# Two expert stages of a gated cross-attention kernel run in two token passes, one half-unit of lag on the down products, neighbouring work moved beside them

## The chip, the cores and the metric

The kernel runs on one core of a Trainium2 chip. The metric is device microseconds of that core from launch to end, the median of the runs given. A run that is profiled is one execution more, with a time of its own; its span, from the first to the last instruction, is a little shorter than its time.

The engines are named as the profile names them: PE (TensorE matmul), PEld (its weight loads), DVE (VectorE), ACT (ScalarE), POOL (GpSimd), SP (SyncE, which only issues transfers here). Each takes its own instructions in order and waits on semaphores that the others raise.

## What is computed

Four residual steps on 8 batches of 100 tokens of width 128: cross-attention over 1444 context rows, a mixture of 64 experts, a second cross-attention, a mixture of 8 experts. The reference, cut to what matters:

```python
x = x + tanh(g_xattn[0]) * L0_xattn(layernorm(x), ctx, ctx, ...)   # 16 heads of 8, softmax over 1444 keys, mask
x = x + tanh(g_ffn[0]) * L0_ffn(layernorm(x), ...)
#   route: sigmoid scores of 64 experts, the best 4 of 8 groups, the best 8 experts, weights normalised;
#   an expert takes its first 128 tokens in token order
#   h = silu(xe @ w1.T) * (xe @ w3.T);  out = sum over the experts of weight * (h @ w2.T);  + a shared expert
x = x + tanh(g_xattn[1]) * L1_xattn(layernorm(x), ctx, ctx, ctxb, ...)  # values times a gate made of ctxb
x = x + tanh(g_ffn[1]) * L1_ffn(layernorm(x), ...)
#   softmax over 8 experts of width 352, the best 2;  y = sum of weight * (silu(x@gate) * (x@up)) @ down
```

## The kernel before

**Order of the stages.** Everything is written out by hand for each engine: attention 0, experts 0, attention 1, experts 1, and between them openings that belong to the next stage. Semaphores are the only order between engines.

**Attention** (`attention(l)`). For each batch, 12 slots of 121 keys. A slot is four score products into two `ps` banks (L1157, in layer 0 a mask product L1161 after it), four exponentials on ACT (L845), and 32 products with the values into `po` (L1178). Beside them run, for the batches ahead, the key products (L1092, then `khi` on ACT at L855 and `klo` on DVE at L414), the value products (L1105, copied by ACT at L869, two POOL operations in layer 1 at L712 and L716), and the row maxima: "quads" of four products into the four `pm` banks (L1127), each reduced by two DVE instructions (L427 in layer 1).

**Before the first scores of layer 1** stand the output of the experts, the layer norm, the queries, the keys and values of batch 0, the keys of batch 1 and all 12 quads of batch 0.

**Layer norm** (`layer_norm`). DVE takes mean and variance, ACT a square root (`root`, with its own activation table), DVE corrects it by one Newton step. For experts it is done in two parts, batches 0 to 5 (part a) during the last batch of attention and 6 and 7 (part b) after it. Routing follows the same parts; in layer 0 the ranks of the tokens (L1342) and the transposed weights (L1321) come after both parts, go to memory (`scratch`, L1456) and return as rows spread over 64 partitions each (L1443).

**Experts** (`experts(l)`). All 800 tokens stay on the chip as `x_hi` and `x_lo`; the weights stream. A unit is 128 hidden rows, two experts of layer 0: 33 units (32 and the shared expert), in layer 1 22. A unit handles both token halves (v = 0, 1; 400 tokens each) with one load of its weights `wts`, split once into `w_hi` (ACT, L921) and `w_lo` (DVE, L531). Per half, in the names that the prediction uses:

- G and U: gate and up products, three matmuls each (L1266), into `ps` and `pm` banks;
- silu on ACT (L929);
- P: the product of silu and up on DVE (L543), which writes `tu` (shown by the profile as `vaug`);
- W: the product with the routing weights `wb` on POOL (L769), which writes `hw` (shown as `tmpf` or `t`);
- D: the down product on PE (L1284), accumulated over all units.

PE runs the four products of unit u + 1 and then the two D of unit u, so that P and W of a half have a whole unit in which to finish. S below is the split on DVE (L531).

Of the kernel before, what the change touches and what calls it, by code (L numbers as in the profile page):

```python
# [27 lines left out]
F32 = mybir.dt.float32  # L28
F32R = mybir.dt.float32r
BF16 = mybir.dt.bfloat16  # L30
U8 = mybir.dt.uint8
ALU = mybir.AluOpType
# [17 lines left out]
EPS = 1e-5  # L50
TOK = B * S
# [11 lines left out]
ROUTE_ROWS = [128 // F0 * UNITS0, E1]  # L63
SPREADS = 2
RING = 4
# [33 lines left out]
PARTS = {"a": (0, 6), "b": (6, 8)}  # L99

TURN_SLOT, LOGITS_SLOT = 4, 6
# [6 lines left out]
def experts_of(u):  # L108

    lo = 128 * u  # L110
    e = lo // I1
    cut = min(I1 * (e + 1) - lo, 128)
    return [(0, cut, e), (cut, 128, e + 1)] if cut < 128 else [(0, 64, e), (64, 128, e)]


def landed(n, slot, ring, each):
# [21 lines left out]
def flamingo(nc, a, out, scratch):  # L138
    with ExitStack() as ctx:
# [77 lines left out]
        q_f32 = [t2[:, 0:HALF], tmpf[:, 2 * HALF:3 * HALF]]  # L217

# [91 lines left out]
        def _(dve):  # L310
# [95 lines left out]
            def attention(l):  # L406
# [1158 lines left out]
```

## Time and profile before

| | |
|---|---|
| median of 2 runs | 1029.94 us (1029.39 to 1030.49) |
| the profiled execution's own time | 1022.25 us |
| its span | 1020.5 us |
| PE, PEld busy | 912.5 us (89%), 614.4 us (60%) |
| DVE busy | 666.4 us (65%) |
| ACT busy | 527.0 us (52%) |
| POOL busy | 279.6 us (27%) |
| chain that ended last | PE 80%, DVE 9%, ACT 6%, DMA 2%, issue 2% |
| mean granted clock | 0.909 of 2.4 GHz |

How to read it: the shares are means over very different stages. In the attention and in the loops over units PE is busy nearly all the time; between them lie stretches in which PE waits, and in which the granted clock of PE goes to half. The chain of waits, read by stretch, tells which engine ends last in each.

### The profile page before, as it was taken

The page shows a single profiled execution, that of the slowest core. Times are in us where ns is not written, and L with a number is a line of the kernel's source. Part 1 is how long each engine was busy: PE and PEld are TensorE (multiplying, and loading weights), DVE is VectorE, ACT ScalarE, POOL GpSimd, SP SyncE. Part 2 cuts the span into 40 slices and gives each one's busy share as a digit, 9 for nine tenths or more (in the row PEclk, how much of TensorE's full clock was granted, in tenths as well). Part 3 has the DMA queues.
Part 4 walks back from the last instruction along what each step waited for, and adds up shares of the span by engine and source line. Part 5 has one row for each costly group of instructions (what it writes and reads, how often), then busy time and mean ns, then how long its engine had stood idle before and what let it go on. Part 6 is the DMA issues. An engine that isn't in the chain of part 4 may idle for free.

```text
span 1020.5 us, 24023 instructions
## 1 busy us (share of the span) xinstructions
PE 912.5 (89%) x9702; PEld 614.4 (60%) x9702; DVE 666.4 (65%) x1312; ACT 527.0 (52%) x1104; POOL 279.6 (27%) x274
## 2 busy tenths in 40 slices
PE   4789899999999988589997769999999999877997
PEld 2246565666656665568885325566666566645885
DVE  8867777677777736645454886778778777215553
ACT  4126465655656576224333115677677676663442
POOL 3500211212112000056665420421322331002664
PEclk9559899999999999689999656999999999787999
DMA  6920504134140310065851640414504503103552
GB/s 190 209 48 3 117 26 94 42 78 116 33 90 19 72 33 3 10 183 176 228 175 53 165 88 1 114 35 89 118 31 89 118 19 72 33 2 90 171 173 78
DMA packets 32794, 88.89 MB, mean 87 GB/s; under 512 B 7118, under 2 KB 16011, under 8 KB 32684
## 3 DMA queue, kind: packets, MB, share of 16 engines
q1 hardware_dynamic: 32684, 87.37, 33.6%
q8 instruction: 76, 1.25, 0.5%
q14 instruction: 34, 0.28, 0.1%
HBM read 47.35 MB, written 0.65 MB: 47 GB/s over the span
## 4 chain that ended last, share of the span: by engine, by line
PE 80%; DVE 9%; ACT 6%; DMA 2%; issue 2%; POOL 0%; SPq 0%; POOLq 0%; DVEq 0%; ACTq 0%
PE ps L1157 21%; PE po L1178 16%; PE pm L1127 9%; PE pm L1284 7%; PE ps L1266 6%; PE pm L1266 5%; ACT probs L845 5%; PE ps L1161 4%; PE pc L1092 4%; PE pc L1105 4%; DVE mx_part L427 3%; DVE junk L430 2%; PE pc L1193 1%; DMA wb<-routing 1%; DMA ctxT<-in_ctxT 1%
## 5 line engine op out<-in xcount | busy, mean ns | idle before, releaser
L845 ACT ACTIVATE probs<-ps 121x400 f32<-121x400 f32 (+1 forms) x768 | 357.4, 503 | 210.8 <-PE ps L1161 125.7
L1157 PE MATMUL ps<-qst,kst 128*121 128x400 f32 (+3 forms) x768 | 319.4, 461 | 31.0 <-ACT probs L845 30.1
L427 DVE TENSOR_REDUCE mx_part<-pm 100x2 f32<-100x964 f32 x192 | 213.5, 1158 | 63.9 <-PE pm L1127 63.9
L1157 PEld LDWEIGHTS ps<-qst,kst 128*121 128x121 f32 (+3 forms) x768 | 141.8, 189 | 147.7 <-ACT probs L845 93.3
L1178 PE MATMUL po<-probs,vaug 121*32 121x100 f32 x6144 | 179.2, 259 | 1.5 <-ACT probs L845 1.5
L430 DVE CUSTOM_DVE_ANT_0 junk<-pm,negq 100x964 bf16<-100x964 f32 x128 | 143.6, 1158 | 52.8 <-PE pm L1127 52.5
L1178 PEld LDWEIGHTS po<-probs,vaug 121*32 121x32 f32 x6144 | 135.2, 113 | 55.4 <-ACT probs L845 32.3
L1127 PE MATMUL pm<-khi,qbd 32*100 32x482 f32 x768 | 131.4, 487 | 22.5 <-DVE mx_part L427 11.0
L769 POOL TENSOR_TENSOR tmpf<-vaug,wb 128x400 f32<-128x400 f32 x55 | 61.2, 1113 | 207.3 <-DMA wb<-routing 137.8
L543 DVE TENSOR_TENSOR vaug<-pm,tmpf 128x400 f32<-128x400 f32 x110 | 62.6, 574 | 82.1 <-PE pm L1266 67.2
L1161 PE MATMUL ps<-negT,ident_b 121*121 121x276 bf16 (+1 forms) x384 | 112.8, 294 | 0.0
L929 ACT ACTIVATE tmpf<-ps 128x400 f32<-128x400 f32 x110 | 55.3, 505 | 98.9 <-PE ps L1266 98.9
L1127 PEld LDWEIGHTS pm<-khi,qbd 32*100 32x100 f32 x768 | 47.5, 173 | 89.5 <-issue 33.0
L1266 PE MATMUL ps<-qsel,qst 128*128 128x400 f32 x330 | 98.9, 410 | 0.9 <-DVE qst L531 0.9
L434 DVE CUSTOM_DVE_ANT_0 junk<-pm,negq 100x482 bf16<-100x482 f32 x128 | 76.7, 655 | 23.8 <-PE pm L1127 23.8
L712 POOL TENSOR_TENSOR vaug<-vraw,early 121x512 f32<-121x512 f32 x24 | 26.9, 1120 | 221.3 <-ACT vraw L869 217.0
L1266 PE MATMUL pm<-qsel,qst 128*128 128x400 f32 x330 | 81.4, 356 | 0.0
L696 POOL TENSOR_TENSOR qst<-qsel,early 96x400 fp32r<-96x400 f32 x64 | 52.7, 854 | 87.1 <-PE po L1178 70.4
L1266 PEld LDWEIGHTS ps<-qsel,qst 128*128 128x128 f32 x330 | 64.6, 200 | 17.0 <-issue 1.4
L712 POOL TENSOR_TENSOR vraw<-vraw,late 121x512 f32<-121x512 f32 x24 | 26.6, 1108 | 175.2 <-ACT vraw L869 174.4
L1266 PEld LDWEIGHTS pm<-qsel,qst 128*128 128x128 f32 x330 | 64.3, 199 | 0.1
L769 POOL TENSOR_TENSOR t<-vaug,wb 128x400 f32<-128x400 f32 x55 | 62.2, 1131 | 0.6 <-PE pm L1284 0.6
(199 smaller groups left out, 833.3 us busy)
## 6 DMA issues: line engine op xcount, KB each, us to landing
kst<-khi SPq DMA_DIRECT2D x128, 180.5 KB, 3.8
wb<-routing SPq DMA_DIRECT2D x102, 200.0 KB, 3.6
ctxT<-in_ctxT SPq DMA_DIRECT2D x16, 722.0 KB, 4.4
kst<-klo SPq DMA_DIRECT2D x64, 180.5 KB, 3.9
wts<-in_experts SPq DMA_DIRECT2D x55, 192.0 KB, 2.6
qsel<-qhi SPq DMA_DIRECT2D x16, 100.0 KB, 2.3
kst<-kst SPq DMA_DIRECT2D x7, 180.5 KB, 3.7
wb<-routing SPq DMA_DIRECT2D x4, 300.0 KB, 3.5
```

Source lines behind the costliest of these rows:

```text
L427: ins = nc.vector.tensor_reduce(parts[:, 2 * i:2 * i + 2, j, x], bank, AX, ALU.max)
L430: ins = nc.vector.tensor_tensor_reduce(junk[:, i], bank, mask, 1.0, -3e38, ALU.add, ALU.max, parts[:, x + i, j, 0:1])
L434: ins = nc.vector.tensor_tensor_reduce(junk[:, i, g % 2, :], pm[0:S, g, 0:MAX_W], negq[:, NK - MAX_W:NK], 1.0, -3e38, ALU.add, ALU.max, pa ...
L543: nc.vector.tensor_tensor(tu[v], pm[:, 2 + v, 0:HALF], sg[v], ALU.mult)\
L769: nc.gpsimd.tensor_tensor(hw[v], tu[v], wb[slot][:, v * HALF:(v + 1) * HALF], ALU.mult).then_inc(m["weighted"], 1)
L845: nc.scalar.activation(probs[t % 2][0:r, g * GQ:(g + 1) * GQ], ps[0:r, n % 2, 0:GQ], ACT.Exp, scale=SCALE).then_inc(s["probs_ready"], 1)
L1127: mm = nc.tensor.matmul(pm[0:S, bank, 0:MAX_W], qbd[b % 2][rows, j * S:(j + 1) * S], khi[b % 2][rows, lo:lo + MAX_W], start=True, stop=Tru ...
L1157: mm = nc.tensor.matmul(ps[0:r, n % 2, 0:GQ], kst[b % 2][0:rows, g, t * KEY_TILE:t * KEY_TILE + r], qst[b % 2][0:rows, g * GQ:(g + 1) * GQ ...
L1161: mm = nc.tensor.matmul(ps[0:r, n % 2, 0:GQ].rearrange("p (j q) -> p j q", q=S)[:, :, MASK_ROWS:S], ident_b[0:r, 0:r], negT[0:r, t, MASK_R ...
L1178: mm = nc.tensor.matmul(po[32 * j:32 * j + 32, g * S:(g + 1) * S], vaug[b % 2][0:r, t, 9 * h:9 * h + 32], probs[t % 2][0:r, h * S:(h + 1) ...
L1266: mm = nc.tensor.matmul(dst, w, x, start=(k == 0), stop=(k == 2))
L1284: nc.tensor.matmul(pm[:, v, 0:HALF], wts[slot][:, 2, :], hw[v], start=False, stop=False, skip_group_check=True).then_inc(m["down_done"], 1)
```

## The change

Experts now run in two passes over the units, first for batches 0 to 3 (half a), then for 4 to 7 (half b): 66 half-units in layer 0 and 44 in layer 1, numbered n. The weights are loaded and split for each half-unit. In each, PE issues G and U of half-unit n and then D of half-unit n - 1 (`LAG = 1`). Rings: 7 weight tiles, 3 split tiles, 5 tiles `wb` of one half, 3 `hw`.

Beside the half-units stand fixed positions for other work. In the first pass: the output of the last batch of attention (n = 0 to 2), the layer norm (n = 3, 4), transposes, logits and routing of half b (n = 7 to 20). In the second pass of layer 0: the output, layer norm and queries of half a (n = 36 to 46), the six key chunks and six value chunks of batches 0 and 1 of layer 1 (n = 30 to 50), and 4 of the 12 quads of batch 0 (8 pairs, n = 49 to 63). Half a is normalised and routed wholly within the last batch of attention; half b of layer 0's expert output and the queries from it move into batch 0 of attention 1. The square root on ACT is replaced by a bit-shift seed and three Newton steps on DVE (`inverse_roots`). The diff, cut to what the prediction speaks of:

```diff
-ROUTE_ROWS = [128 // F0 * UNITS0, E1]
-RING = 4
+W_RING, SPLIT_RING, WB_RING, H_RING = 7, 3, 5, 3
+LAG = 1
-PARTS = {"a": (0, 6), "b": (6, 8)}
+PARTS = {"a": (0, HB), "b": (HB, B)}
+STATS_AT, NORM_AT, TURN_AT, SPLIT_AT, LOGITS_AT, ROUTER_AT = 3, 4, 7, 8, 9, 10
+ROUTE_AT, RANKS_AT = [11, 11], 18
+ACROSS_AT = [20, 16]
+EARLY_K = [UNITS0 - 3, UNITS0 - 2, UNITS0 - 1, UNITS0 + 1, UNITS0 + 2, UNITS0 + 4]
+EARLY_V = [UNITS0, UNITS0 + 3, UNITS0 + 6, UNITS0 + 9, UNITS0 + 13, UNITS0 + 17]
+FIRST_OUT, FIRST_TURN, FIRST_QUERIES = 3, 10, 12
+FIRST_MAX, MAX_STEP, EARLY_PAIRS = UNITS0 + 16, 2, 8
...
+            def inverse_roots(part):
...
+                step(nc.vector.tensor_scalar(f.bitcast(I32), v.bitcast(I32), 1, None, ALU.arith_shift_right))
+                step(nc.vector.tensor_scalar(r.bitcast(I32), f.bitcast(I32), -1.0, float(ROOT_SEED), ALU.mult, ALU.add))
+                for _ in range(3):
+                    step(nc.vector.tensor_tensor(f, r, r, ALU.mult))
+                    step(nc.vector.scalar_tensor_tensor(f, f, -0.5, v, ALU.mult, ALU.mult))
+                    step(nc.vector.scalar_tensor_tensor(r, f, 1.5, r, ALU.add, ALU.mult))
...
             def experts(l):
-                m = M[l]
...
+                units = UNITS[l]
+                for n in range(2 * units):
+                    prod(l, n)
+                    if n + 2 < 2 * units:
+                        weights_low(l, n + 2)
+                    rest_of_half(l, n)
+                    if l == 0:
+                        first_half(n)
+                    elif n == units + FIRST_OUT + 1:
+                        moe_out(1, "a")
...
+                for n in range(2 * UNITS[l]):
+                    weigh(n)
+                    if l == 0:
+                        for i in range(6):
+                            if n == EARLY_V[i] + 2:
+                                values(1, i // 3, i % 3)
...
+                for n in range(2 * units):
+                    silu(l, n)
+                    if n + 2 < 2 * units:
+                        weights_high(l, n + 2)
...
+                    if n == ROUTER_AT + l:
+                        router(l, "b")
...
+                    if l == 0:
+                        for i in range(6):
+                            if n == EARLY_K[i] + 1:
+                                early_k_high(i // 3, i % 3)
+                            if n == EARLY_V[i] + 1:
+                                early_v_raw(i // 3, i % 3)
...
+                if l == 0:
+                    for i in range(6):
+                        if n == EARLY_K[i]:
+                            if i >= 1:
+                                pe.wait_ge(A[1]["klo_ready"], i)
+                            if sum(at < n for at in EARLY_V):
+                                pe.wait_ge(A[1]["vraw_ready"], sum(at < n for at in EARLY_V))
+                            early_k(i // 3, i % 3)
+                        if n == EARLY_V[i]:
+                            pe.wait_ge(A[1]["klo_ready"], sum(at < n for at in EARLY_K))
...
+                def down(n):
+                    v = n // units
...
+                    pe.wait_ge(m["weighted"], n + 1)
+                    nc.tensor.matmul(sum_bank[v][:, 0:HALF], wts[n % W_RING][:, 2, :], hw[n % H_RING], start=False, stop=False,
+                                     skip_group_check=True).then_inc(m["down_done"], 1)
...
+                for n in range(2 * units):
+                    gate_up(n)
+                    if n >= LAG:
+                        down(n - LAG)
+                    beside_half(l, n)
+                for n in range(2 * units - LAG, 2 * units):
+                    down(n)
```

What stands on PE in the loop before: four groups of products of unit u + 1 (L1266, each row x3), then the two D of unit u (L1284).

```order
L1266 MATMUL ps<-qsel,qst 128x400 x3
L1266 MATMUL pm<-qsel,qst 128x400 x3
L1266 MATMUL ps<-qsel,qst 128x400 x3
L1266 MATMUL pm<-qsel,qst 128x400 x3
L1284 MATMUL pm<-tmpf,wts 128x400
L1284 MATMUL pm<-t,wts 128x400
```

And now, in the second pass of layer 0 around the first two key chunks (L1543 is the key product, L1611 G and U, L1640 D; the waits of each row are shown):

```order
L1640 MATMUL pm<-oraw,wts 128x400 [waits mweighted0]
L1543 MATMUL pc<-ctxT,late 128x482 [waits ctx_in1_0,dve_done]
L1611 MATMUL ps<-qsel,w_hi 128x400 [waits msilu_done0,mw_low0]
L1611 MATMUL ps<-qsel,w_lo 128x400
L1611 MATMUL ps<-qsel,w_hi 128x400
L1611 MATMUL pm<-qsel,w_hi 128x400 [waits mprod_done0]
L1611 MATMUL pm<-qsel,w_lo 128x400
L1611 MATMUL pm<-qsel,w_hi 128x400
L1640 MATMUL pm<-tmpf,wts 128x400 [waits mweighted0]
L1543 MATMUL pc<-ctxT,late 128x482 [waits klo_ready1]
```

Between one D and the next there is now only one G and one U; a key chunk stands behind D and waits for DVE's `klo` of the chunk before it.

On DVE the loop before is one S (L531) and two P (L543) for a unit:

```order
L531 TENSOR_TENSOR qst<-wts,qst 128x256
L543 TENSOR_TENSOR vaug<-pm,tmpf 128x400 x2
L531 TENSOR_TENSOR qst<-wts,qst 128x256
L543 TENSOR_TENSOR vaug<-pm,tmpf 128x400 x2
```

Now it is one P (L659) and one S (L648) for a half-unit, and behind S the moved work of that half-unit, here routing of half b at n = 11 and 12:

```order
L659 TENSOR_TENSOR qlo<-pm,tmpf 128x400
L648 TENSOR_TENSOR w_lo<-wts,w_hi 128x256
L767 TENSOR_SCALAR ctxT<-ctxT 100x256
L768 RECIPROCAL ctxT<-ctxT 100x256
L769 TENSOR_TENSOR ctxT<-ctxT,late 100x256
L659 TENSOR_TENSOR qhi<-pm,tmpf 128x400
L648 TENSOR_TENSOR w_lo<-wts,w_hi 128x256
L775 MAX klo<-ctxT 100x8 x16
L659 TENSOR_TENSOR qlo<-pm,tmpf 128x400
L648 TENSOR_TENSOR w_lo<-wts,w_hi 128x256
```

S has moved directly behind every P, and the next P stands behind the moved rows.

## Rows read from the trace of the kernel before

**Rows 1.** Busy us by stage: length, PE, PEld, DVE, ACT, POOL, PEclk, DMA share, GB/s

```profile
406.44:437.64 31.20, 16.35 (x84) 13.69 (x84) 15.78 (x66) 9.19 (x16) 1.09 (x2) 0.63 0.16 40
437.64:552.75 115.11, 114.47 (x505) 93.56 (x506) 56.89 (x94) 42.25 (x91) 71.54 (x65) 0.98 0.58 172
552.75:604.29 51.54, 33.42 (x117) 15.35 (x114) 43.80 (x72) 10.56 (x16) 19.27 (x19) 0.65 0.55 125
912.28:936.37 24.09, 13.09 (x48) 10.30 (x48) 11.09 (x35) 9.16 (x16) 1.09 (x2) 0.65 0.15 41
936.37:1012.45 76.08, 75.45 (x329) 60.98 (x330) 41.69 (x61) 27.52 (x58) 47.50 (x43) 0.98 0.51 153
1012.45:1020.50 8.05, 1.43 (x11) 0.83 (x8) 1.50 (x2) 0.83 (x1) 0.00 (x0) 0.89 0.19 51
```

**Rows 2.** Chain of waits between attention 0 and the first D

```profile
410.68 0.18 DVE var L335
416.99 1.20 DVE vaug L588 x16
429.98 2.20 DMA routing<-ones_f
432.77 3.72 DMA wb<-routing
```

**Rows 3.** Instructions in order of time, last units of layer 1: start, duration

```profile
1006.81 0.70 PE L1266 MATMUL pm<-qsel,qst 128*128 128x400 f32 x3
1007.90 0.71 PE L1266 MATMUL pm<-qsel,qst 128*128 128x400 f32 x3
1008.70 0.57 DVE L543 TENSOR_TENSOR vaug<-pm,tmpf 128x400 f32<-128x400 f32 x1 [0.51 <-PE pm L1266]
1010.43 1.03 POOL L769 TENSOR_TENSOR t<-vaug,wb 128x400 f32<-128x400 f32 x1
1011.51 0.94 PE L1284 MATMUL pm<-t,wts 128*128 128x400 f32 x2
1012.29 0.50 PE L1307 MATMUL pm<-zero_b 128*128 128x400 bf16 x2
```

**Rows 4.** Instructions in order of time: S and W at the same moment

```profile
493.52 0.43 DVE L531 TENSOR_TENSOR qst<-wts,qst 128x256 fp32r<-128x256 f32 x1
493.53 1.35 POOL L769 TENSOR_TENSOR tmpf<-vaug,wb 128x400 f32<-128x400 f32 x1 [1.38 <-DVE vaug L543]
```

**Rows 5.** Groups by line: count, busy us, mean ns, idle before

```profile
L414 DVE SCALAR_TENSOR_TENSOR klo<-pc,late,khi 128x482 fp32r<-128x482 f32 (+1 forms) x21 | 14.9, 710 | 0.7 <-ACT khi L855 0.7
L855 ACT ACTIVATE khi<-pc,late 128x482 fp32r<-128x482 f32 (+1 forms) x21 | 13.9, 662 | 18.1 <-PE pc L1092 18.1
L712 POOL TENSOR_TENSOR vraw<-vraw,late 121x512 f32<-121x512 f32 x24 | 26.6, 1108 | 175.2 <-ACT vraw L869 174.4
```

**Rows 6.** Chain of waits, table load in the last batch, and opening of attention 1

```profile
371.55 1.28 ACT L845
...
589.11 10.70 DVE mx_part L427 x10
...
604.29 0.63 PE ps L1157
...
634.15 0.81 PE pc L1092 x2
```

**Rows 7.** Busy time by stretch, as Rows 1, where the granted clock changes

```profile
571.60:575.00 3.40, 2.31 (x8) 0.78 (x8) 3.40 (x4) 1.02 (x2) 3.32 (x4) 1.00 0.95 224
604.30:629.65 25.35, 24.05 (x204) 13.51 (x204) 13.23 (x13) 10.99 (x23) 0.00 (x0) 0.50 0.00 1
878.80:892.50 13.70, 13.04 (x122) 9.68 (x123) 2.37 (x9) 7.09 (x17) 0.00 (x0) 0.50 0.00 1
```

**Rows 8.** Transfers by tile: count, KB each, us from issue to landing

```profile
kst<-khi SPq DMA_DIRECT2D x128, 180.5 KB, 3.8
...
wts<-in_experts SPq DMA_DIRECT2D x55, 192.0 KB, 2.6
```

More of the change, by code:

```diff
@@ L1243, in slots @@
                         beside(b, t)
[L1245 removed]
+                for k in range(0 if l == 0 else EARLY_PAIRS // 2, QUADS):
                     max_quad(0, k)
[L1247 removed]
+                    if l == 0 and k in FIRST_K_AFTER:
                         k_chunk(1, FIRST_K_AFTER.index(k))
@@ new lines, in early_max @@
+            def early_max(p):
+                s, (kind, j, c), i = A[1], MAX_QUADS[1][p // 2], p % 2
+                if p == 0:
+                    pe.wait_ge(s["qbd_ready"], 1)
+                    pe.wait_ge(s["khi_ready"], 3)
+                    pe.wait_ge(dve_done, marks["q_takena"])
+                else:
+                    pe.wait_ge(s["max_taken"], p)
+                for bank in range(2):
+                    g = 2 * i + bank
+                    mm = nc.tensor.matmul(pm[0:S, bank, 0:MAX_W], qbd[0][32 * g:32 * g + 32, j * S:(j + 1) * S],
+                                          khi[0][32 * g:32 * g + 32, MAX_STARTS[c]:MAX_STARTS[c] + MAX_W],
+                                          start=True, stop=True, tile_position=(32 * g, 0))
+                mm.then_inc(s["chunk_ready"], 1)
@@ L1263, in product, with experts @@
+            def experts(l):
+                m, units = M[l], UNITS[l]
                 def product(dst, hi, lo, x_high, x_low):
@@ L1317, in weights_across, with gate_up @@
-            def weights_across(l, e):
-                pe.wait_ge(dve_done, marks[f"weights{l}"])
-                w3 = rw[:, 0:B * e].rearrange("p (b e) -> p b e", e=e)
-                for b in range(B):
-                    mm = nc.tensor.transpose(pm[0:e, b // HB, (b % HB) * 128:(b % HB) * 128 + S], w3[:, b, :],
-                                             ident[0:S, 0:S])
-                step(mm, f"wT{l}")
+                def gate_up(n):
+                    v, slot = n // units, n % SPLIT_RING
+                    pe.wait_ge(m["w_low"], n + 1)
+                    if n % units == 0:
+                        pe.wait_ge(dve_done, marks[f"tokens{l}{'ab'[v]}"])
+                    if n >= 2:
+                        pe.wait_ge(m["silu_done"], n - 1)
+                    product(gate_bank[n % 2][:, 0:HALF], w_hi[slot][:, 0, :], w_lo[slot][:, 0, :], x_hi[v], x_lo[v])\
+                        .then_inc(m["gate_ready"], 1)
+                    if n >= 2:
+                        pe.wait_ge(m["prod_done"], n - 1)
+                    product(up_bank[n % 2][:, 0:HALF], w_hi[slot][:, 1, :], w_lo[slot][:, 1, :], x_hi[v], x_lo[v])\
+                        .then_inc(m["up_ready"], 1)
@@ L1425, in experts @@
             def experts(l):
[L1426 to L1440 removed]
+                m, units = M[l], UNITS[l]
@@ L1560 @@
     out = nc.dram_tensor("out_dram", (B, S, D), F32, kind="ExternalOutput").ap()
-    scratch = [nc.dram_tensor(f"routing{l}", (ROUTE_ROWS[l], TOK), F32, kind="Internal").ap() for l in range(2)]
+    scratch = [nc.dram_tensor(f"routing{l}", (2 * ROUTE_ROWS[l], HALF), F32, kind="Internal").ap() for l in range(2)]
     flamingo(nc, aps, out, scratch)
```

1023 lines of the change are left out of this document (604 added, 419 removed), and 3 rows, old and new, of the table PE_STEPS.

## Prediction

> **What bounds the kernel now.** I read the page first (PE 89% busy, 80% of the chain that ended last), then the chain of waits by stretch, then busy time by stage with the stages' own ends. [rows 1] is that last view. In the loops over units (437.64 to 552.75 and 936.37 to 1012.45) PE is busy for 114.47 of 115.11 us and 75.45 of 76.08 us: PE alone bounds them, at 115.11 / 66 = 1.74 us per half-unit. Between the loops and the attention stand three stretches in which PE mostly waits: 31.20, 51.54 and 24.09 us, and a tail of 8.05. In the first and third the chain runs through DVE's layer norm and routing, the write of the weights to memory and back [rows 2]; in the second, from 570 on, through DVE's row maxima [rows 6]. The change sets out to put these 115 us beside other work, and pays for it in the loops. So the question is what a half-unit costs when D follows at a distance of one half-unit.
>
> **The lag.** Between the end of U(n) and D(n), PE now has only D(n-1) and G, U of n+1 to do. The chain that must fit in between, from [rows 3]: U is over at 1007.90 + 0.71 = 1008.61, P starts at 1008.70 (0.10 later) and takes 0.57. S follows P at once and W starts beside it; in [rows 4] S starts at 493.52, ends at 493.95, and W, begun beside it, ends at 494.88: 0.93 after S instead of 1.03 after its own start. So W is over 0.41 + 0.93 = 1.34 after P (S begins about 0.02 before P is recorded as over). D starts 0.05 after W (1010.43 + 1.03 to 1011.51), and takes 0.78 to the next product when it had to wait (1011.51 to 1012.29). Then G and U of the half-unit after next: 1.09 (1006.81 to 1007.90), and 0.16 until the last one is recorded as over (0.71 less 0.55). From U(n) to U(n+2): 0.10 + 0.57 + 1.34 + 0.05 + 0.78 + 1.09 + 0.16 = 4.09, or 2.04 us per half-unit against 1.74. PE stands still for 0.3 in each. Bounds: W without S beside it (1.03 after 0.1) gives 3.88, so 1.94; nothing below 1.74.
>
> The Trainium skill, page "SBUF — State Buffer", section "Who interferes with whom", states that a DVE instruction with two SBUF inputs contends with a GpSimd instruction that reads SBUF, and that the second to issue blocks fully until the first is over. S has two SBUF inputs, and [rows 4] agrees in kind, with W 1.35 instead of 1.03; by the full block W would end 1.03 after S, the half-unit would take 2.09, and 108 of them 5 us more than I count.
>
> **Layer 0, loop and the 31 us before it.** Now 31.20 + 115.11 = 146.3 from the last product with the values to the last D. After:
> - First D: half a's weights leave ACT one slot before attention ends, about 3.2 us before its last product. Write and read back cost 2.20 and 3.72, two issues about 0.5 each [rows 2], W and D 1.1: 8.1, so 4.9 after that product. Then 65 x 2.04 + 0.8 = 133.4. Together 138.3.
> - Half b's layer norm and routing, n = 3 to 20, on DVE. DVE is free about 1.0 us per half-unit (2.04 less P 0.57 and S 0.43). The seed and three Newton steps are 12 dependent instructions of 0.18 [rows 2] and gaps of 0.02, with statistics 3.4: 2.3 too long. The routing steps cost, scaled from 2 batches to 4, 1.8, 1.2, 1.2 (16 maxima take 1.20 in [rows 2]), 2.3, 2.8 and 1.4 at n = 11, 12, 13, 14, 16, 18: together 4.5 too long, and about 2 more where W holds them up as it holds S. The exponential at n = 10 makes ACT load a table twice, 1.28 each [rows 6]: 1.8. PE's own transposes and ranks 2. A late P delays every second D; alternate delays partly absorb each other. I take 12 of 13.
> - Keys and values of batches 0 and 1, n = 30 to 39: six key chunks of 0.81 on PE [rows 6]. Each waits for `klo` of the chunk before, which DVE writes after P and S of that half-unit (0.10 + 0.57 + 0.41 + 0.71 [rows 5], and `khi` of 0.66 on ACT in time for it): 1.9 after U is over, then 0.81, 1.09, 0.16, so 3.96 per half-unit. That holds for two key chunks and two value chunks (n = 31, 32, 35, 36) and the value chunk at 33, five times 1.9; three other half-units (30, 34, 37) wait less, 0.8 to 1.2. Together 13.
> - n = 38 to 52: layer norm of half a 2.5 too long, three value chunks 0.7 each, POOL's two value operations (1.11 each [rows 5]) between two W five times about 1.1, queries and transposes 2: 11 after absorption.
> - Eight pairs of maxima on DVE, 1.07 each ([rows 6], 10.70 for ten): the product for each ends only about 1.5 after U, so P comes 0.6 late: 5.
> - Transfers: a half-unit now moves 392 KB (192 of weights [rows 8], 200 of `wb`: 128 rows of 400 numbers), in 2.04 us some 197 GB/s, where [rows 1] shows 172 at a share of 0.58; beside the key copies of the second pass rows of `wb` come late at some: 3.
>
> Sum 182.3, so **+36**.
>
> **The clock.** In n = 31 to 36 PE stands still about 1.25 of 3.96 us. In [rows 7] PE was busy 2.31 of 3.40 us before 575.0, and after that its clock was 0.50, through 25 us of nearly full work up to 629.65. At half clock these half-units cost 2 us more each. Bounds 0 (it stays) and 11 (it falls at once); I take 6, a fall in the middle, since the busy share is near that of the row.
>
> **Before the first scores of layer 1.** 51.54 now. What is left: 8 of 12 quads, 16 x 1.07 = 17.1, from the end of the last quad's maxima (599.81) to the first scores (604.29) 4.5 [rows 6], and 0.9 to fill: 22.5. **-29.** The clock is low in this stretch and after it now [rows 7], and will be so again.
>
> **The rest.** Last batches of attention: without the square root ACT loads no table there (two of 1.28 each [rows 6], in both layers), and in layer 1 PE's clock did not need to fall for 13.70 us [rows 7]: -2.5 and -4.5. Batch 0 of attention 1 takes DVE's work for half b: +1. Layer 1's experts now 24.09 + 76.08 = 100.2; after 4.9 + 43 x 2.04 + 0.8 = 93.4, and 7 for the norm (2.3), table loads (1.8), routing (2) and PE's small products (1): 100.4, **0**. The tail has half the tokens to write: **-2**.
>
> Sum: 36 + 6 - 29 - 7 + 1 + 0 - 2 = **+5**. The profiled execution took 1022.25 us with 1020.5 of span; so it would take 1027, and the median, 7.7 above the profiled execution for the kernel before, **1035**. What is saved in the three stretches and the tail, some 90 us, is paid back in the loops: 33 by the lag (108 x 0.30), some 57 by the moved work.
>
> **The rivals.**
> - *The moved work fits in* (the other side). Each half-unit leaves PE 0.3 and DVE 1.0 us; summed over 66 this is more than the moved work. Against it: it comes in lumps of 2 to 3 us, and with a lag of one there is no stock of finished W to live on. Without any of the 57 us (44 in layer 0, 6 for the clock, 7 in layer 1) the time is 978, with half 1006; it decides at 26 below the forecast's sum, so where less than 55% of them are felt. Chance 0.15, time 1002.
> - *The clock stays low inside the passes.* Every stall of 2 us or more (n = 4, 11, 15, 17, 40, and the keys) may drop it; at half clock a half-unit takes 3.5. A low stretch as long as 878.80 to 892.50 [rows 7] costs 13.7 x (1 - 2.04 / 3.5) = 5.7. Four of these: 1058. For it: [rows 7]. Against: in the loops PE is busy 85% of the time even with the lag. Chance 0.20.
> - *Transfers bound the second pass.* At n = 53 to 56 half-units need 1.6 MB, 12 key copies of 180.5 KB [rows 8] 2.2 MB, queries 0.6: 4.4 MB in about 9.4 us, where 172 GB/s at a share of 0.58 [rows 1] means at most some 300 GB/s, 5 us late. If the same happens behind the two context loads at n = 22, 10 more: 1045. Chance 0.07.
> - *The forecast*, 1018 to 1050: chance 0.58.
>
> **How the numbers follow.** 2% of 1029.94 is 20.6, about what a measurement of this kernel can tell from no change. Faster (below 1009): 0.13 of the first rival and 0.01 of the forecast, 0.14. Slower (above 1050.5): 0.17 of the clock, 0.02 of the transfers, 0.05 of the forecast's edge, 0.24. Same: 0.62. The range takes the forecast's 1018 to 1050 out to 1008 and 1058 for eight in ten: it takes in half of each rival, and the bounds of the lag (1.94 to 2.04 is -11 to 0) and of the clock (-6 to +5).
>
> **What would show it.** Lag: in a quiet stretch (n = 22 to 28, and the second pass of layer 1) D every 2.04 us, PE waiting 0.3 before each for POOL; at 1.75 the step is wrong, and the time some 30 lower. Keys: D about every 4 us at n = 31 to 36, PE waiting for `klo`. Opening: first scores of layer 1 some 22 us after the last D. First D: about 5 us after attention's last product. Clock: 1.00 throughout the passes but for the keys. If the passes take 150 and 90 us instead of 182 and 100, the first rival holds.

## The result and the profile after

| | before | changed kernel |
|---|---|---|
| median | 1026.25 us (10 runs) | 1185.56 us (11 runs, 1181.12 to 1191.19) |
| ratio, 95% interval | | 1.155 (1.1513 to 1.1587) |
| the profiled execution's own time, its span | 1022.25, 1020.5 us | 1188.85, 1187.1 us |
| PE, DVE busy | 89%, 65% | 83%, 58% |
| mean granted clock | 0.909 | 0.868 |

The change costs 159 us; forecast was 1035, with a range up to 1058. The view by stage tells where it lies. Columns as in [rows 1]; the stages are: attention 0's last product to the first D, the half-units of layer 0, the opening of attention 1, attention 1's last product to the first D, the half-units of layer 1, the tail.

```profile
406.42:414.10 7.68, 3.01 (x18) 2.54 (x17) 2.18 (x6) 3.27 (x6) 1.03 (x1) 0.89 0.12 39
414.10:745.46 331.36, 212.53 (x650) 142.41 (x650) 105.02 (x258) 67.19 (x145) 87.47 (x86) 0.75 0.32 98
745.46:768.11 22.65, 13.54 (x43) 4.51 (x42) 20.34 (x20) 2.02 (x3) 2.35 (x3) 0.50 0.07 20
1079.92:1084.17 4.25, 3.00 (x18) 2.52 (x17) 1.81 (x6) 3.27 (x6) 1.07 (x1) 1.00 0.78 161
1084.17:1181.72 97.55, 88.89 (x366) 64.51 (x366) 48.90 (x122) 36.76 (x88) 47.50 (x43) 0.97 0.61 162
1181.72:1187.06 5.34, 0.81 (x5) 0.40 (x4) 0.75 (x1) 0.49 (x1) 0.00 (x0) 0.69 0.15 38
```

Layer 0 takes 7.68 + 331.36 = 339.0 us where I had 182.3. That is 157 of the 162 us by which this profiled execution (1188.85) exceeds what the sum gave for it (1027). The other stages shown are near their forecast: the opening 22.65 (22.5), layer 1 4.25 + 97.55 = 101.8 (100.4), the tail 5.34 (8.05 - 2). In layer 0 no engine is full, and the transfers are at a share of 0.32 and 98 GB/s, less than the 0.58 and 172 of [rows 1].

Who waits there is seen in the order of time, around n = 13 of the first pass (start, duration, and in brackets the idle time before it and who ended it):

```profile
471.97 1.03 POOL L961 TENSOR_TENSOR hw<-qlo,wb 128x400 f32<-128x400 f32 x1 [3.49 <-DMA wb<-routing]
472.41 0.40 ACT L1128 CAST w_hi<-wts 128x256 fp32r<-128x256 f32 x1 [1.85 <-DMA wts<-in_experts]
472.85 0.43 DVE L648 TENSOR_TENSOR w_lo<-wts,w_hi 128x256 fp32r<-128x256 f32 x1 [1.50 <-ACT w_hi L1128]
473.05 1.03 PE L1640 MATMUL pm<-hw,wts 128*128 128x400 f32 x2 [2.48 <-POOL hw L961]
...
476.65 1.03 POOL L961 TENSOR_TENSOR oraw<-qhi,wb 128x400 f32<-128x400 f32 x1 [3.65 <-DMA wb<-routing]
477.09 0.41 ACT L1128 CAST w_hi<-wts 128x256 fp32r<-128x256 f32 x1 [1.47 <-DMA wts<-in_experts]
```

From one W to the next it is 476.65 - 471.97 = 4.68 us, and both W and the copy of the weights wait for a transfer. SP is held as well: its issue of a load of weights takes about 4 us there (median 3.98 from the eighth half-unit of layer 0 on).

```profile
473.66 0.49 SPq L1771 DMA_DIRECT2D wb<-routing  x1
474.20 3.97 SPq L1760 DMA_DIRECT2D wts<-in_experts  x1
```

The list of transfers between 430 and 520 us, against 2.6 in [rows 8]:

```profile
wts<-in_experts SPq DMA_DIRECT2D x20, 192.0 KB, 12.4
wb<-routing SPq DMA_DIRECT2D x19, 200.0 KB
```

(The second row has no landing time because its copies post another number of completions than 16, see below.) On the page that gives the copy of the weights 102 us of waiting, all of it in layer 0:

```profile
L1128 ACT CAST w_hi<-wts 128x256 fp32r<-128x256 f32 x110 | 44.1, 401 | 102.2 <-DMA wts<-in_experts 102.0
```

**What is special about the transfers of layer 0.** The kernel before loads `wb` with two transfers of 64 partitions each; the changed one joins them:

```diff
-for i in range(2):
-    sp.dma_start(wb[slot][64 * i:64 * i + 64, :],
-                 scratch[0][bass.ds(u * 2 + i, 1), :].broadcast_to([64, TOK]))
+sp.dma_start(to[:], scratch[0][base + 2 * u:base + 2 * u + 2, :].unsqueeze(1)
+             .broadcast_to([2, 64, HALF]))
```

In layer 1 there is still one transfer for each expert. The trace has a record of every packet. From 455 to 495 us, 1085 packets of 1600 B (those of `wb`) take 67 ns each in the median, and for 30.8 of the 40 us exactly two of them are under way. On the same core, layer 1's packets of that size are spread over anything from one to sixteen and a few more at a time. Their completions agree: a joined transfer posts three updates of its semaphore (42 for 14 transfers), each of the others sixteen.

So my theory: a source whose outermost size is 2 is served by 2 of the 16 DMA engines. Each then has 64 packets, one every 0.064 us, 4.1 to 4.2 us, and its share of the 128 packets of a load of weights, 128 / 16 = 8, in 0.5: 4.7 us for a half-unit. The weights stand behind these packets on the same two engines, so they are late too, and ACT, DVE, PE and D in their wake.

The Trainium skill, page "DMA: Bandwidth & Descriptors", section "Why a DMA increments its semaphore by 16 and not by 1", states that the number of engines is the largest up to 16 that divides the slowest dimension of both sides that is not 1, and that only these engines post a completion of their own, the issuing engine writing the rest of the count itself; its section "Rules for kernel authors" warns of an outermost dimension under 16. The packets here agree, and so do the three updates, one from each of two engines and one for the rest. It is the rule that speaks against this change, and I had not held the diff against it.

### The profile page after: what moved, and what is told of

The parts are those of the page before. It is cut to its first block and busy times, and to the rows that moved or that the text cites. A ratio compares the mean times of both kernels' runs of the same rounds, so it can differ in the third digit from the quotient of the medians.

```text
span 1187.1 us, 24416 instructions
## 1 busy us (share of the span) xinstructions
PE 985.2 (83%) x9702; PEld 639.2 (54%) x9702; DVE 685.3 (58%) x1428; ACT 535.0 (45%) x1152; POOL 272.1 (23%) x272
## 5 line engine op out<-in xcount | busy, mean ns | idle before, releaser
L1405 PE MATMUL ps<-qst,kst 128*121 128x400 f32 (+3 forms) x768 | 321.8, 465 | 26.8 <-ACT probs L1049 26.0
L498 DVE TENSOR_REDUCE mx_part<-pm 100x2 f32<-100x964 f32 x184 | 204.6, 1158 | 69.7 <-PE pm L1371 69.6
L1371 PE MATMUL pm<-khi,qbd 32*100 32x482 f32 x752 | 128.2, 491 | 19.0 <-DVE mx_part L501 9.3
L1611 PE MATMUL ps<-qsel,w_hi 128*128 128x400 f32 x220 | 125.3, 570 | 0.0
L648 DVE TENSOR_TENSOR w_lo<-wts,w_hi 128x256 fp32r<-128x256 f32 x110 | 50.6, 460 | 82.5 <-ACT w_hi L1128 82.3
L659 DVE TENSOR_TENSOR qhi<-pm,tmpf 128x400 f32<-128x400 f32 x55 | 31.6, 575 | 105.1 <-PE pm L1611 59.3
L1128 ACT CAST w_hi<-wts 128x256 fp32r<-128x256 f32 x110 | 44.1, 401 | 102.2 <-DMA wts<-in_experts 102.0
L1611 PE MATMUL pm<-qsel,w_hi 128*128 128x400 f32 x220 | 88.5, 402 | 0.0
L892 POOL TENSOR_TENSOR qst<-qsel,early 96x400 fp32r<-96x400 f32 x64 | 53.3, 861 | 136.7 <-PE po L1426 122.7
L659 DVE TENSOR_TENSOR qlo<-pm,tmpf 128x400 f32<-128x400 f32 x55 | 31.6, 574 | 89.5 <-PE pm L1611 60.0
L1611 PEld LDWEIGHTS ps<-qsel,w_hi 128*128 128x128 f32 x220 | 51.7, 235 | 20.0 <-issue 11.7
```

What stands on the lines that cost most here:

```text
L498: ins = nc.vector.tensor_reduce(parts[:, 2 * i:2 * i + 2, j, x], bank, AX, ALU.max)
L659: nc.vector.tensor_tensor(tu[n % 2], up_bank[n % 2][:, 0:HALF], sg[n % 2], ALU.mult).then_inc(m["prod_done"], 1)
L1371: mm = nc.tensor.matmul(pm[0:S, bank, 0:MAX_W], qbd[b % 2][rows, j * S:(j + 1) * S], khi[b % 2][rows, lo:lo + MAX_W], start=True, stop=Tru ...
L1405: mm = nc.tensor.matmul(ps[0:r, n % 2, 0:GQ], kst[b % 2][0:rows, g, t * KEY_TILE:t * KEY_TILE + r], qst[b % 2][0:rows, g * GQ:(g + 1) * GQ ...
L1611: mm = nc.tensor.matmul(dst, w, x, start=(k == 0), stop=(k == 2))
```

## The experiments

**1. Undo the joining alone (e1_two_spreads).** The diffs here and below are cut; they leave out the counts of the semaphores.

```diff
-sp.dma_start(to[:], scratch[0][base + 2 * u:base + 2 * u + 2, :].unsqueeze(1).broadcast_to([2, 64, HALF]))
+for i in range(2):
+    sp.dma_start(to[64 * i:64 * i + 64, :],
+                 scratch[0][base + 2 * u + i:base + 2 * u + i + 1, :].broadcast_to([64, HALF]))
```

> Only the copy of the routing weights in layer 0 is undone: two transfers of 64 partitions for each half-unit, as the kernel before has them, in place of one whose source has an outer size of 2. Bytes, packets (128 of 1600 B) and lag stay. Theory 'two engines': in the changed kernel the 1600 B packets of 455 to 495 us run two at a time for 30.8 of 40 us, 64 after one another on each of two DMA engines at 0.064 us, 4.2 us, and behind them that engine's share of the weights; so a half-unit lasts 4.7 us and weights land 12.3 us after issue. With two transfers the weights land in about 2.6 us, the half-unit is 2.04 us in quiet stretches, the experts of layer 0 take the 182 us that my prediction gave them instead of 339, and the time is 1186 - 157 = 1029 (1005 to 1050). Rival 'bytes': 392 KB in 256 packets for each half-unit are too much for the transfers however they are split; then 1186 within 10. Rival 'lag': the loop D, release of a weight tile, load, split, G, D turns too slowly with a lag of one; then above 1150.

Measured: 1034.19 us (5 runs), ratio 1.0073 (1.0046 to 1.0100). By stage, layer 0:

```profile
401.03:405.54 4.51, 3.01 (x18) 2.53 (x17) 2.06 (x6) 3.27 (x6) 1.08 (x2) 1.00 0.41 136
405.54:587.12 181.58, 150.77 (x650) 107.51 (x650) 108.90 (x259) 61.67 (x145) 89.57 (x85) 0.97 0.60 177
```

186.1 us instead of 339.0, with the same bytes and the same packets of data (182 for the layer and 1029 for the whole were expected); weights land in 2.6 us again from 455 to 475, and SP's issue of them is short again (median 0.43 us):

```profile
463.06 0.33 SPq L1760 DMA_DIRECT2D wts<-in_experts  x1
```

'Bytes' and 'lag' fall. That full queues of two engines held SP's issue is an inference; that the issue was long with the joined transfer and short without it is what the two traces show. The granted clock, too, is 0.97 in place of 0.75, and PE's 650 products take 150.77 us of busy time instead of 212.53: the lower clock of the changed kernel came with PE's waiting and went with it.

**2. Do the joining alone, in the kernel before (e2_before_joined).**

```diff
-for i in range(2):
-    sp.dma_start(wb[slot][64 * i:64 * i + 64, :], scratch[0][bass.ds(u * 2 + i, 1), :].broadcast_to([64, TOK]))
+sp.dma_start(wb[slot][:], scratch[0][bass.ds(u * 2, 2), :].unsqueeze(1).broadcast_to([2, 64, TOK]))
```

> The kernel before, with that one thing done alone: the two transfers of routing weights of a unit of layer 0 joined into one with an outer size of 2. Bytes, packets (128 of 3200 B), order and lag of the kernel before stay. 'Two engines': 64 packets of 3200 B after one another on each of two engines, at the 0.126 us that half of them took in 455 to 495 us of the kernel before, are 8.1 us, and 8 packets of the weights on the same engine 0.5: 8.6 us for a unit instead of 3.49, so 33 x 5.1 = 168 less what four rings hide: about 1180 (1140 to 1230). 'Bytes' and 'lag': no change, 1026 within 10.

Measured: 1203.86 us (1 run). PE in the order of time:

```profile
474.01 1.20 PE L1266 MATMUL pm<-qsel,qst 128*128 128x400 f32 x3
475.01 1.53 PE L1284 MATMUL pm<-tmpf,wts 128*128 128x400 f32 x2
...
482.51 1.18 PE L1266 MATMUL pm<-qsel,qst 128*128 128x400 f32 x3
483.51 0.85 PE L1284 MATMUL pm<-tmpf,wts 128*128 128x400 f32 x2
```

483.51 - 475.01 = 8.50 us for a unit, 8.6 expected, 3.49 before; the time is within the 1140 to 1230 expected. From 460 to 520 us two packets of 3200 B are under way for 53.3 of 60 us. Half the bytes of weights, the old order and the old lag don't help. The one line is enough, in either kernel.

**3. Lag of two with the joined transfer (e3_lag2_joined)**: `LAG = 2` in place of 1.

> The changed kernel with LAG = 2 and nothing else: D of a half-unit stands behind G and U of the second one after it. 'Two engines': the transfers set 4.7 us for each half-unit of layer 0 whatever the lag; layer 0 the same within 5; layer 1 loses the 0.3 us of waiting in each of 44 half-units, 13: about 1172 (1160 to 1190). 'Lag': layer 0 too falls towards 2 us for a half-unit, below 1080.

Measured: 1178.17 us (1 run); layer 0 again 339.0 us (7.69 to the first D and the row below), layer 1 91.5 instead of 101.8. The lag doesn't touch the loss.

```profile
409.06:740.35 331.29, 213.74 (x643) 139.93 (x643) 104.32 (x257) 61.48 (x143) 86.85 (x86) 0.72 0.32 98
```

**4. One transfer on 16 engines, and one on four (e5_copies8, e6_copies2).** Each row lies `COPIES` times in memory:

```diff
-scratch[0][base + 2 * u:base + 2 * u + 2, :].unsqueeze(1).broadcast_to([2, 64, HALF])
+scratch[0][base + 2 * u:base + 2 * u + 2, :, :].rearrange("r c n -> (r c) n")
+    .unsqueeze(1).broadcast_to([2 * COPIES, 64 // COPIES, HALF])
```

> The changed kernel, one transfer of routing weights for each half-unit as in it, but each row lies 8 times in memory, so that the source's outer size is 16 and not 2. Lag 1. 'Two engines': with an outer size of 16 the same 128 packets of 1600 B go to 16 DMA engines, weights land in about 2.6 us and layer 0 is as in e1 (186 us from attention's last product to the last D), although it is one transfer and not two. Besides, e1 shows SP issuing every 0.63 us where its queue is full, six transfers for each half-unit where key copies pass (n = 59 to 63: 4.3 us each); here they are five: up to 4 us less, and the eightfold write costs the first D about 2. Time 1026 to 1036. If it is the number of transfers that matters and not their outer size, it stays near 1186.

> As e5 but each row lies twice, so that the outer size is 4: a step between 2 and 16. 'Two engines' says four engines with 32 packets of 0.064 us each, 2.05 us, and 8 packets of weights, 0.5: no half-unit of layer 0 under 2.57 us in the mean, against 2.0 in e1's quiet stretch (n = 20 to 27); weights land later than in e1. Layer 0 195 to 215 us, time 1040 to 1065. If the outer size does not set the number of engines, as e5 or as the changed kernel.

Measured: outer size 16: 1037.88 us (1.0090, 1.0058 to 1.0121), layer 0 191.6 us, sixteen updates for a transfer. Outer size 4: 1053.00 us (1 run), layer 0 214.7 us, five updates, and the most frequent number of 1600 B packets under way is four. The half-units of layer 0, outer size 16 and then 4:

```profile
412.36:597.40 185.04, 151.93 (x650) 108.29 (x650) 108.73 (x258) 61.57 (x145) 89.29 (x85) 0.96 0.66 176
407.49:616.10 208.61, 160.54 (x650) 112.56 (x650) 108.15 (x258) 62.45 (x145) 88.29 (x85) 0.92 0.53 155
```

So layer 0 takes 339.0, 214.7 and 191.6 us with 2, 4 and 16: it is the outer size that counts, and not that there is one transfer.

How the loss spreads is not as I expected. Seven half-units (n = 20 to 27) take 14.2 us in e1, 19.1 with four engines, 38.8 with two. With two, six of them take 4.78 each from start of D to start of D, and the seventh, in which SP waits for the landing of half b's weights in memory, 9.37. With four, those six take 2.00 each as in e1, less than the 2.57 that I gave as the least, and the seventh 6.28 (3.48 with sixteen). I take it that they live on tiles loaded before; no run tried that. Most of the 23 us above e5 lies in the second pass: 6.1 more from D(37) to D(48), 6.7 to D(58), 7.8 to D(65).

e5 is 5 us above its expectation for layer 0, and its time 2 above its range: the eightfold write makes the first D 2.0 us later, the three half-units after that take 2.9 more than in e1, and D(27) to D(30), where SP waits for the second write, 3.0 more; D(58) to D(65) takes 3.2 less (19.4), of the "up to 4" for the issue saved.

**5. Lag of two with two transfers (e4_lag2_split).**

> Two transfers as in e1, and LAG = 2. My lag step says that with a lag of one PE waits 0.3 us in each quiet half-unit for P and W, 33 us over both layers, and that some 57 us of moved work cost time because there is no stock of finished W. With a lag of two the half-unit should be PE's own 1.74 us in quiet stretches and part of the lumps be absorbed: 30 to 70 us below e1. If DVE or the transfers (three issues on one queue for each half-unit) bound the passes instead of the chain through P and W, less than 10 below e1.

Measured: 1019.76 us, ratio to before 0.9937 (0.9912 to 0.9962), 14.4 below e1: a miss, half of the least expected. Layer 1 gains 9.2 us (92.0 after 101.2), as the waits of 0.3 say (44 x 0.30 = 13). Layer 0 gains 2.8, not 20 and more. So the moved work costs its time with either lag, and the waits for W were mostly hidden beneath it. What holds the end of the second pass here stands in SP's queue (start, duration of the issue):

```profile
559.30 0.59 SPq L1760 DMA_DIRECT2D wts<-in_experts  x1
559.93 1.48 SPq L1772 DMA_DIRECT2D wb<-routing  x2
561.45 0.59 SPq L1789 DMA_DIRECT2D kst<-khi  x1
562.09 0.59 SPq L1789 DMA_DIRECT2D kst<-klo  x1
562.72 0.59 SPq L1789 DMA_DIRECT2D kst<-khi  x1
563.35 0.58 SPq L1760 DMA_DIRECT2D wts<-in_experts  x1
```

Six issues one behind another, 4.05 us from one load of weights to the next, and D(60) to D(62) each come 3.8 to 4.9 us after the D before.

**6. One transfer of 16 and a lag of two (e7_copies8_lag2), then the moved work spaced out (e8_spaced, and its parts e9_ctx and e12_kv).** In e8 the positions change, nothing is left out; the contexts go in four pieces each, and the key copies, till now at four half-units in a row, at every second one:

```diff
-EARLY_K = [UNITS0 - 3, UNITS0 - 2, UNITS0 - 1, UNITS0 + 1, UNITS0 + 2, UNITS0 + 4]
-EARLY_V = [UNITS0, UNITS0 + 3, UNITS0 + 6, UNITS0 + 9, UNITS0 + 13, UNITS0 + 17]
+EARLY_K = [30, 34, 38, 40, 49, 53]
+EARLY_V = [32, 36, 42, 47, 51, 55]
+CONTEXT_AT = [[22, 23, 24, 25], [26, 28, 30, 32]]
-EARLY_KST = [UNITS0 + 3, UNITS0 + 20]
+EARLY_KST = [[40, 42, 44, 46], [57, 59, 61, 63]]
```

> e5 with LAG = 2, so e4 with one transfer of routing weights in place of two. In e4 SP issues without a pause in the second pass of layer 0, 0.63 us each, and where key copies pass (n = 58 to 62) a half-unit takes 3.8 to 4.9 us, six issues. Theory 'SP's issues bound that stretch': five issues, 0.7 less in each of some 8 half-units, and the passes before it no longer at 1.9: 4 to 8 below e4's 1019.8, so 1012 to 1016. If SP does not bind, within 3 of e4.

> e7 with the moved work spaced out, nothing left out: each context of 722 KB in four pieces (n = 22 to 25 and 26, 28, 30, 32), a key or value chunk in every second half-unit at most (30 to 55), the key copies three at every second half-unit and those of batch 1 only from n = 57 on, when no weights are left to load. Theory: the passes lose time not to the amount of moved work but to its lumps. In e4 the half-units behind the contexts (n = 28, 29) take 8.2 and 2.6 instead of 1.76, some 7 too much; seven half-units with keys (30 to 36) take 26.2 where PE's own work is 7 x 1.76 + 8 x 0.5 = 16 to 18, some 9 too much; the key copies (59 to 62) 16.3 instead of about 9, some 7 too much. All three gone: 20 below e7, about 995 (988 to 1003). Rival: DVE and POOL are loaded so far that the same time shows up elsewhere; then above 1006.

> e7 with the contexts in pieces alone (n = 22 to 25 and 26, 28, 30, 32 in place of both whole at n = 22). In e7 the three half-units from the end of D(27) to that of D(30) take 14.2 us, in e8, with all of the spacing, 11.3. If the contexts' bytes ahead of the weights were the cause, this alone gives the 3 and more, some 5 of the 9 too much. Rival: SP stands at n = 22 behind the write of half b's weights and its landing, and nothing is issued meanwhile; then this stretch stays above 11.

> e7 with the key and value chunks in every second half-unit alone (key copies follow them, still one group for each half-unit). From the end of D(30) to that of D(37): 23.8 in e7, where key and value chunks wait for the copy of the one before; here about 16.5, as in e8, 7 less; the stretch of key copies (58 to 65, 21.6) does not get shorter. Rival: PE's waits there come from late weights, not from the chunks; then 22 or more.

Measured: e7 1016.37 us (0.9878, 0.9822 to 0.9935), e8 998.70 us (0.9676, 0.9609 to 0.9742), e9 1013.64 and e12 1007.20 (1 run each). Time in us from the end of one D of layer 0 to that of another, from the trace (e1 and the changed kernel have a lag of one; with a lag of two D(n) stands one half-unit later among the moved work, so that single rows of theirs are not quite the same stretch):

| D of n | after | e1 | e4 | e7 | e9 | e12 | e8 | e10 | e11 |
|---|---|---|---|---|---|---|---|---|---|
| 3 to 20 | 80.0 | 48.1 | 43.9 | 44.0 | 43.9 | 43.9 | 43.9 | 43.9 | 43.9 |
| 20 to 27 | 38.8 | 14.2 | 13.2 | 14.7 | 16.2 | 14.7 | 14.8 | 13.6 | 12.3 |
| 27 to 30 | 16.9 | 9.0 | 15.0 | 14.2 | 14.3 | 12.3 | 11.3 | 9.2 | 13.4 |
| 30 to 37 | 32.7 | 25.9 | 23.7 | 23.8 | 29.0 | 16.5 | 16.5 | 16.5 | 16.5 |
| 37 to 48 | 59.5 | 29.6 | 28.6 | 27.6 | 27.3 | 28.5 | 26.0 | 25.9 | 25.9 |
| 48 to 58 | 50.5 | 25.0 | 26.0 | 22.9 | 21.9 | 25.6 | 26.8 | 26.1 | 31.3 |
| 58 to 65 | 39.6 | 22.6 | 21.1 | 21.6 | 22.9 | 17.6 | 12.2 | 12.2 | 12.7 |

e8 is as expected in sum. The chunks in every second half-unit take 7 us from 30 to 37, alone (e12) as in e8. The contexts in pieces alone (e9) give nothing: 14.3, and the keys behind them come later (29.0). That meets the rival, SP standing behind the write of half b's weights; e10 below tries it. The key copies, spaced out and later, give 58 to 65 its 12.2, seven times PE's own 1.74 (e12, which moves them by two half-units only, has 17.6, where I expected no gain); how much of it is spacing and how much the later place, behind most loads of weights, no run separates.

e7 disproves a part of its own theory. Its interval overlaps that of e4, five issues instead of six leave 58 to 65 as it was (21.6), and the 3 us come from 48 to 58. The traces show why: with six issues the transfers keep up, with five they do not. The stretch of the key copies in e4 and then in e7, and the landing of the weights in each:

```profile
557.00:572.00 15.00, 11.69 (x47) 7.54 (x48) 7.13 (x12) 3.84 (x9) 6.03 (x6) 1.00 0.81 224
wts<-in_experts SPq DMA_DIRECT2D x5, 192.0 KB, 3.4
...
555.00:570.00 15.00, 11.08 (x46) 6.96 (x45) 8.45 (x13) 4.15 (x10) 6.94 (x8) 1.00 1.04 219
wts<-in_experts SPq DMA_DIRECT2D x7, 192.0 KB, 8.0
```

In e7 SP comes round every 3.2 to 3.6 us instead of 4.05, the share of the transfers goes from 0.81 to 1.04 at about the same GB/s, and weights land 8.0 us after issue instead of 3.4: now the transfers themselves bind, at nearly the same pace.

In e8's half-units of layer 0 PE is busy for 141.39 of 158.09 us, those of layer 1 take 85.22:

```profile
407.39:565.48 158.09, 141.39 (x643) 106.89 (x643) 107.80 (x257) 60.88 (x143) 90.09 (x85) 0.98 0.74 202
906.18:991.40 85.22, 80.05 (x360) 64.31 (x359) 49.23 (x119) 36.63 (x87) 47.04 (x43) 0.98 0.68 183
```

**7. Three more shifts (e10_spaced2), and the same with two transfers (e11_spaced2_two).** The key copies of batch 1 stand one half-unit later as well.

```diff
-sp.wait_ge(m["w_out"], 16 * (v + 1))
+if part == "a":
+    sp.wait_ge(m["w_out"], 16)
...
+if n == units:
+    sp.wait_ge(m["w_out"], 32)
...
-if n == EARLY_QSEL + i:
+if n == EARLY_QSEL + 2 * i:
```

> e8 with three more shifts: SP waits for the landing of half b's weights in memory only before their first reader (n = 28 instead of 22, so that it goes on issuing meanwhile), the copies of queries go every second half-unit (n = 47, 49, 51) and POOL's work on them starts later. Theory: in e8 the stretch from D(27) to D(30) takes 11.3 instead of 5.3, because SP stood 5 us behind that write, and D(48) to D(58) takes 26.8 instead of some 21, because SP issues four copies at three half-units in a row: 8 below e8, about 990. Rival: no change within 3, if the key and context data themselves are what is late.

> e10 with two transfers of 64 partitions for each half-unit of layer 0 and each row once in memory, in place of one transfer of outer size 16 and each row eight times. The write is then shorter (the first D some 2 us earlier), and SP has 66 more transfers of 0.49 to 0.63 us to issue. If SP's issuing still binds anywhere in the second pass: slower than e10 by 3 to 10; if not: faster by 2 to 3.

Measured: e10 995.77 us (0.9716, 0.9687 to 0.9746), not to be told from e8, whose interval overlaps. In the table 27 to 30 gains 2.1 of the 6 expected, so most of what holds that stretch stays open, and 48 to 58 next to nothing: a miss; there ACT still waits for weights that SP issues late. e11 1001.49 us (0.9772, 0.9738 to 0.9806): 5.7 above e10 in the medians, with 48 to 58 at 31.3 instead of 26.1 and 27 to 30 at 13.4 instead of 9.2. The intervals just overlap, but the two stretches are those in which SP has extra transfers to issue. e8 and e10 beat both kernels, by some 3% the kernel before and by 16% the changed one.

## Why the prediction was wrong, and where it was right

**The step that failed** is the last item of layer 0, "Transfers: a half-unit now moves 392 KB ... 3". I costed the routing weights by their bytes, against a rate of the kernel before; the one landing of `wb` in the sum, 3.72 of [rows 2], is that of the old form. That `wb` of layer 0 changed its form from two transfers to one was in the diff, and I put no price on it. What the runs showed in its place: its packets go two at a time, for 4.1 us and more of each half-unit, and the weights, W and D wait behind them, 4.68 us from one W to the next instead of 2.04. It was worth 1185.56 - 1034.19 = 151 us. The rival "transfers bound the second pass" named the right resource with a wrong mechanism (bursts of bytes, 5 to 15 us) and place: the transfers bound both passes, at a share of 0.32. A mean share over 16 engines doesn't tell that two of them are full.

**The rest of the sum** can be read in e1, which is the changed kernel without that one line. It takes 1034.19 us; I had said 1035. That is closer than the working: the sum gave 1027 for a profiled execution, and e1's took 1032.40; the 7.7 us that I added to come to a median were those of two runs, over ten runs the kernel before has 4.0, and e1 has 1.8. Term by term:

- *First D* 4.5 us after attention's last product (4.9).
- *The lag.* Seven quiet half-units take 14.2 us, 2.03 each (2.04). In layer 1's second pass of the changed kernel W starts at

```profile
1153.84 1.11 POOL L961 TENSOR_TENSOR tmpf<-qhi,wb 128x400 f32<-128x400 f32 x1 [1.02 <-PE po L1640]
...
1169.84 1.12 POOL L961 TENSOR_TENSOR oraw<-qhi,wb 128x400 f32<-128x400 f32 x1 [1.04 <-PE po L1640]
```

  eight half-units in 16.00, 2.00 each. The mean is right, but the single ones alternate (1.79 and 2.21 in e1), and only every second D waits for W, where I had each wait 0.3. In e1:

```profile
466.08 0.94 PE L1640 MATMUL pm<-oraw,wts 128*128 128x400 f32 x2 [0.18 <-POOL oraw L961]
466.49 0.42 DVE L648 TENSOR_TENSOR w_lo<-wts,w_hi 128x256 fp32r<-128x256 f32 x1
466.70 1.11 POOL L961 TENSOR_TENSOR tmpf<-qhi,wb 128x400 f32<-128x400 f32 x1 [0.68 <-DVE qhi L659]
467.94 0.86 PE L1640 MATMUL pm<-tmpf,wts 128*128 128x400 f32 x2
```

  W begins 0.21 after S here and ends 0.90 after it (0.90 to 0.93 from 457 to 475 us). The full block, as I took it from the Trainium skill, page "SBUF — State Buffer", section "Who interferes with whom", would have W end 1.03 after S and a half-unit take 2.09; the trace does not bear that out here.
- *Norm and routing of half b*: n = 3 to 20 take 48.1, that is 17 x 2.04 and 13.4 more (12).
- *Keys.* As worked out, each product waits for `klo` of the chunk before (e1, order of time; L1543 is a key chunk, L1550 a value chunk):

```profile
487.15 0.83 PE L1640 MATMUL pm<-hw,wts 128*128 128x400 f32 x2
488.23 0.71 DVE L672 SCALAR_TENSOR_TENSOR klo<-pc,late,khi 128x482 fp32r<-128x482 f32 x1
488.99 1.07 PE L1543 MATMUL pc<-ctxT,late 128*128 128x480 f32 x2 [1.01 <-DVE klo L672]
491.00 0.83 PE L1640 MATMUL pm<-oraw,wts 128*128 128x400 f32 x2
492.08 0.71 DVE L672 SCALAR_TENSOR_TENSOR klo<-pc,late,khi 128x480 fp32r<-128x480 f32 x1
492.85 1.14 PE L1550 MATMUL pc<-late,ctxT 128*121 128x128 f32 x8 [0.84 <-DVE klo L672]
495.11 0.83 PE L1640 MATMUL po<-tmpf,wts 128*128 128x400 f32 x2
```

  From D to D 3.85 and 4.11 (3.96), and PE waits for DVE's `klo` each time; 30 to 37 take 25.9, 11.6 above 7 x 2.04 (most of my 13).
- *n = 38 to 52 (11), eight maxima (5), transfers beside the key copies (3)*: 19 for D(37) to D(65). 37 to 48 is 7.2, 48 to 58 4.6 and 58 to 65 8.3 above 2.04 each, together 20.1. The sum is near, but its parts were not tried one by one, and one of them has the wrong cause. Of the eight pairs of maxima only two or three fall into 58 to 65, the same in e8 and e4, both with a lag of two; e8 needs 12.2 us for that stretch, PE's own time, and e4 21.1. So it is the key copies. In e1 and e4 it is their issues on SP, 0.59 us and a gap of 0.04 each, which I did not count; with one issue fewer (e7) it is the transfers themselves, whose bytes I counted against some 300 GB/s, where e7 has 219 at a share of 1.04. Of a moved transfer, issue and bytes both belong in the sum. That the maxima cost nothing at a lag of one is not shown.
- *The contexts.* 27 to 30 is 2.9 above 2.04 each; the sum had nothing there, the rival 10.
- *The clock, +6.* Wrong: in e1 it is 0.97 over the loop, and 1.00, the upper level (2.4 GHz), through the keys, 478 to 515 us. The rival "the clock stays low inside the passes" falls with it; in the changed kernel the mean of 0.75 in layer 0 came with PE's waiting for transfers, and it did not set the time: e3, at 0.72, has the same 339.0 us there.
- *Opening* 22.2 (22.5), *layer 1* 4.26 + 96.91 = 101.2 (100.4), *tail* 5.39 (6).
- *Attention 0, -2.5, and attention 1, -3.5.* Attention 1 is not seen: 314.7 us in e1 against 308.0 before, but the profiles of kernels that have the same attention 1 go from 305.0 (e9) to 316.5 (e3). Attention 0 ends at 401.03 in e1, 5.4 earlier than before, but at 406.42 in the changed kernel, which has the same one. Terms of that size can't be read from one profile, and it stays open what moves them.

So by the spans of the profiles e1 is 10.1 us above the kernel before, where the sum had 5: layer 0 +39.8 (36, and 6 for the clock), opening -29.3 (-29), attention -5.4 and +6.7 (-2.5 and -3.5), layer 1 +1.0 (0), tail -2.7 (-2). That 1034.19 meets 1035 to a microsecond is luck; that it lies in the range is not. One thing in the sum was wrong though the sum held. I added 0.30 us of lag for all 108 half-units to the moved work, as if they were separate. e4 shows 2.8 us of lag in layer 0 and 9.2 in layer 1: in layer 0 the lumps are paid with a lag of two as well. Of the two it is the lumps that were to be taken away, and taking them away (e8) gave 17 us in layer 0. The rival "the moved work fits in" was thus right of a kernel with other positions and a lag of two, and wrong of this one.

## What to carry to other kernels

Read every changed transfer for its form, not only for its bytes: which dimension is outermost in source and destination, and how many packets then stand on one DMA engine; two transfers joined into one more than doubled the time of a turn here (2.03 to 4.68 us, 3.49 to 8.50 in the kernel before). A low mean share of the transfers (0.32) with long landings (12.4 us) and long issues (4 us) was the sign of two full engines here. Work moved beside a loop was paid by its lumps, by its issues on a queue and by its bytes, so spread it over more turns and count both.

## What the runs showed of the hardware

- Packets of 1600 B took 67 ns each in the median, with two engines, four or sixteen; on one of two engines they followed one another every 0.064 us, so that the 64 of a joined transfer lasted some 4.1 us. With outer sizes 2, 4 and 16 the semaphore was updated 3, 5 and 16 times for a transfer.
- A transfer on two engines holds up others that use all sixteen: the weights (8 packets on each engine, in the queue behind) landed 12.4 us after issue instead of 2.6, and SP's issue of them took 3.98 us in the median instead of 0.43.
- SP issues one transfer in about 0.63 us when it does so without a pause (0.59 and a gap of 0.04), so six transfers (of 100 to 192 KB) for each half-unit bound it at 4.05 us (e4). With five, the transfers were full instead: share 1.04 at 219 GB/s, weights landing after 8.0 us instead of 3.4 (e7).
- The product W on POOL took 1.03 us alone, 1.11 when it began 0.2 us after S on DVE, and 1.35 when it began with S [rows 4].
